# Low halves of a float16 split made from the SBUF rows with a scale factor, instead of from a scaled copy in PSUM

## What was changed

ACT no longer writes the scaled float32 copy of a slice into bank 6, and no longer waits for the low half of the slice before. DVE computes the low half as `y * scale - yh` from `y` in SBUF, in one instruction with two operations. The semaphore between the copy and the low half goes.

```diff
-        b_state, b_out, b_y, b_norm = bank[1], bank[4:6], bank[6], bank[7]
+        b_state, b_out, b_norm = bank[1], bank[4:6], bank[7]
...
-                    if u * NQ + q >= 1:
-                        act.wait_ge(yl_ready, u * NQ + q)
                     cols = slice(q * QW, (q + 1) * QW)
-                    nc.scalar.activation(b_y[:, :].rearrange("p (a w) -> p a w", w=QW), y[:, u % NG, :, cols], ACT.Copy,
-                                         scale=scale(u)).then_inc(ys_ready, 1)
                     nc.scalar.activation(yh[u % 2][:, :, cols], y[:, u % NG, :, cols], ACT.Copy,
                                          scale=scale(u)).then_inc(yh_ready, 1)
...
                 def low(u, q):
                     dve.wait_ge(yh_ready, u * NQ + q + 1)
                     cols = slice(q * QW, (q + 1) * QW)
-                    dve.wait_ge(ys_ready, u * NQ + q + 1)
-                    nc.vector.tensor_tensor(
-                        yl[u % 2][:, :, cols], b_y[:, :].rearrange("p (a w) -> p a w", w=QW),
-                        yh[u % 2][:, :, cols], ALU.subtract).then_inc(yl_ready, 1)
+                    nc.vector.scalar_tensor_tensor(
+                        out=yl[u % 2][:, :, cols], in0=y[:, u % NG, :, cols], scalar=scale(u), in1=yh[u % 2][:, :, cols],
+                        op0=ALU.mult, op1=ALU.subtract).then_inc(yl_ready, 1)
```

More of the change, by code:

```diff
@@ L170, in program @@
         scale_ready = sem("scale_ready")
-        ys_ready = sem("ys_ready")
         yh_ready = sem("yh_ready")
```

## The program it belongs to

```python
def reference(X, Wp, bp, Wf, bf, w_gate, w_up, w_down):   # X: (4, 2048, 256)
    xp = (einsum('btd,de->bte', X, Wp) + bp).reshape(B, T, 4, D)
    f = (sine_positional_encoding(T, D) @ Wf + bf).reshape(T, 3, D)
    # both padded with zeros to length L = 2T
    y = xp[:, :, 0, :]
    for i in range(3):
        conv = irfft(rfft(y, axis=1) * rfft(f, axis=0)[None, :, i, :], n=L, axis=1)
        y = conv * xp[:, :, i + 1, :]
    x = layernorm(X + y[:, :T, :])
    h = silu(x @ wg.T) * (x @ wu.T)        # hidden width 768, int32 weights / 127
    return layernorm(x + h @ wd.T)
```

## Where the time went without the edit

| | us |
|---|---|
| median of 3 runs (751.05 to 753.83) | 753.18 |
| profiled execution, device time | 753.14 |
| its span in the trace | 751.3 |
| TensorE matmul (PE) busy | 727.7 (97%) |
| DVE busy | 551.1 (73%) |
| ACT busy | 487.8 (65%) |
| GpSimd (POOL) busy | 420.6 (56%) |

### Profiler output for the unedited kernel

How to read it: one execution, slowest core, us unless ns; L and a number is a source line. 1 busy time by engine, 2 the same in 40 slices (tenths; PEclk the granted TensorE clock), 3 DMA queues, 4 the chain that set the end, 5 groups by cost and what they waited for, 6 DMA issues and landing times.

```text
span 751.3 us, 16076 instructions
## 1 busy us (share of the span) xinstructions
PE 727.7 (97%) x5936; PEld 546.2 (73%) x5936; DVE 551.1 (73%) x1083; ACT 487.8 (65%) x962; POOL 420.6 (56%) x483
## 2 busy tenths in 40 slices
PE   6999999999899999999999999999999999999995
PEld 5878878888678888888887888645665566555663
DVE  4898778777678888888887888856666565665644
ACT  3445554444368888888887665566677777677753
POOL 3445554444234444444434443988888878888653
PEclk9999999999999999999999999999999999999998
DMA  8659858999799998999999997633445344442312
GB/s 295 204 190 301 287 190 281 320 321 317 253 298 263 257 265 249 272 268 268 258 261 250 311 271 234 227 57 70 100 104 122 85 92 106 110 116 57 71 51 76
DMA packets 193676, 152.69 MB, mean 203 GB/s; under 512 B 35776, under 2 KB 177216, under 8 KB 193344
## 3 DMA queue, kind: packets, MB, share of 16 engines
q1 hardware_dynamic: 191744, 146.36, 68.0%
q10 hardware_dynamic: 1856, 5.31, 2.1%
HBM read 109.45 MB, written 34.34 MB: 191 GB/s over the span
## 4 chain that ended last, share of the span: by engine, by line
PE 83%; DMA 6%; DVE 3%; POOL 3%; issue 2%; ACT 2%; SPq 0%; POOLq 0%; DVEq 0%; ACTq 0%
PE bank L399 21%; PE bank L475 20%; PE bank L455 16%; PE bank L496 10%; PE bank L412 6%; DMA toep<-filter_rows 4%; PE bank L433 3%; PE bank L434 3%; PE bank L435 3%; POOL x L240 1%; POOL y L1054 1%; DMA gates<-toep 1%; DMA xr<-in_X 1%; PE bank L512 1%; DVE wfx L847 1%
## 5 line engine op out<-in xcount | busy, mean ns | idle before, releaser
L1054 POOL TENSOR_TENSOR y<-y,gate 128x512 f32<-128x512 f32 (+1 forms) x108 | 123.9, 1158 | 163.6 <-DVE y L860 147.6
L399 PE MATMUL bank<-wps,xs 128*128 128x512 f32 x768 | 183.6, 398 | 8.3 <-DVE wps L793 7.2
L455 PE MATMUL bank<-prod,ei 128*128 128x256 f32 x720 | 185.9, 381 | 0.0
L399 PEld LDWEIGHTS bank<-wps,xs 128*128 128x128 f32 x768 | 144.8, 191 | 39.9 <-POOL xs L1081 7.8
L835 DVE TENSOR_TENSOR prod<-bank,wfx 128x512 f32<-128x512 f32 x180 | 124.3, 690 | 36.7 <-PE bank L412 36.4
L1081 POOL TENSOR_TENSOR xs<-xt,xs 128x256 fp32r<-128x256 f32 x128 | 93.5, 741 | 101.8 <-ACT xs L610 101.8
L475 PE MATMUL bank<-xh,wq 128*128 128x512 f16 x384 | 145.8, 380 | 1.1 <-DVE hf L918 0.7
L475 PE MATMUL bank<-xl,wq 128*128 128x512 f16 x384 | 145.7, 379 | 0.0
L1073 POOL TENSOR_TENSOR hl<-hf,hh 128x512 f16<-128x512 f32 x95 | 110.5, 1166 | 54.3 <-ACT hh L674 54.3
L455 PEld LDWEIGHTS bank<-prod,ei 128*128 128x128 f32 x720 | 123.0, 191 | 11.2
L639 ACT ACTIVATE y<-bank,iscl 128x512 f32<-128x512 f32 x96 | 65.9, 687 | 84.8 <-PE bank L435 84.5
(11 more groups left out here) (82 smaller groups left out, 1218.9 us busy)
## 6 DMA issues: line engine op xcount, KB each, us to landing
toep<-filter_rows SPq DMA_DIRECT2D x43, 1024.0 KB, 7.7
gate<-gates SPq DMA_DIRECT2D x48, 512.0 KB, 4.2
xt<-in_XT SPq DMA_DIRECT2D x31, 512.0 KB, 5.0
gates<-st SPq DMA_DIRECT2D x24, 512.0 KB, 4.0
gates<-toep SPq DMA_DIRECT2D x24, 512.0 KB, 4.0
xr<-in_X SPq DMA_DIRECT2D x16, 512.0 KB, 4.7
out_x<-oo SPq DMA_DIRECT2D x15, 512.0 KB, 3.2
toep<-filter_rows SPq DMA_DIRECT2D x10, 512.0 KB, 6.2
```

The source lines that it names most:

```text
L399: mm = pe.matmul(b_proj[n % PBK][:, :], xs[:, n % XSS, hx, k, :], wps[:, hw, k, p * 512:(p + 1) * 512], start=(k == 0 and q == 0), stop=(k ...
L455: mm = pe.matmul(b_out[m % 2][:, half * W:(half + 1) * W], ei[:, h, e0 * P:(e0 + 1) * P], prod[:, n % 3, h, :], start=(h == 0), stop=(h == 1))
L1054: nc.gpsimd.tensor_tensor(y[:, u % NG, a:a + count, :], y[:, u % NG, a:a + count, :], gate[:, a:a + count, :], ALU.mult).then_inc(gated, 1)
```

## Expected

TensorE was taken to set the pace where the change acts, with DVE's increase hidden. Gains of 0.7 us at the hand-over and 1 us in waits for products sum to 1.7 us, giving 751.5 us, range 748.6 to 754.6.

## On the chip

The edit cost 0.6% of the run time.

| | before | after |
|---|---|---|
| median, us | 752.43 (7 runs, 750.85 to 753.95) | 757.49 (7 runs, 755.80 to 759.83) |
| ratio to before | | 1.006, 95% interval 1.004 to 1.0079 |
| span of the profiled execution, us | 751.3 | 757.4 |
| DVE busy, us | 551.1 | 581.2 |
| ACT busy, us | 487.8 | 428.6 |

The change makes the kernel 5.1 us slower (the interval is 3.0 to 5.9 us). The two profiled executions differ by 6.1 us in span, since the one after lies high among its seven. ACT lost 59 us of work and DVE's busy time grew by 30, with the same number of instructions on DVE (1083).

The account below looks back on a forecast made before the run.

Parts of the forecast that it names:

- TensorE sets the pace in the units, and ACT's copy is off the path: From 320 to 390 us TensorE is busy all 70.00 us, DVE 60.48, ACT 58.57; the 682 ns scaled copy is off that path.
- The new low half takes 690 to 740 ns: DVE's low half, 687 ns in the old form, was put at 690 to 740 ns: at worst 5 us more over 96.
- DVE has room for 0.4 us more per low half, so the increase stays hidden: From 320 to 390 us DVE idles 9.5 us for about 21 low halves, 0.4 us each, hiding the longer low half.
- A gain of 0.7 us at the hand-over from projection to the units, and about 1 us in waits for products: TensorE's chain at the hand-over loses 0.7 us; weight loads' 8.6 us of waits for products shrink by perhaps 1 us.
- The strongest way to the other side: Two-source SBUF low half beside GpSimd takes 0.9 us or more, products come late at TensorE: 758 us; chance of slower 0.07.

## Review

### Why the prediction was wrong

The forecast was a small gain, to 751.5 us (748.6 to 754.6); measured were 757.49 us after 752.43. In the words used here, ACT makes the float16 high half of a slice and DVE the low half. DVE also makes a product for TensorE in each of the 16 steps of a unit. In every second step its gather adds a result in PSUM to the rows in SBUF, and GpSimd then multiplies these rows.

**TensorE sets the pace in the units, and ACT's copy is off the path: right for the kernel before.** With ACT's copy and wait taken out alone the kernel took 753.0 us beside 752.84.

**The new low half takes 690 to 740 ns: this is the step that failed.** It was sized from a like instruction with two SBUF sources in the feed-forward stage (1024 elements, 1243 ns) and from the gather (742 ns). That holds while GpSimd is idle: 25 of the 96 low halves took 0.73 to 0.75 us. But 71 began while a GpSimd instruction ran, and those took 1.21 us on average. The mean was 1091 ns, and DVE's low halves took 104.7 us in all, where 96 at 687 ns are 66. The main cause of the 5.1 us is this stall of DVE behind GpSimd: with GpSimd's multiply cut to 16 of 256 columns the changed kernel took 752.08 us and its low half 745 ns, while the kernel before with the same cut took 752.23.

The change moved the low half's first source from PSUM to SBUF, so that both sources lie in SBUF. Low halves that began under a GpSimd instruction ended 0.54 to 0.55 us after it, all 71 of them. It is the sources that matter, and not the form with two operations or its scale factor: the gather is of the same form with one source in PSUM, and the 15 gathers of the changed kernel that began under a GpSimd instruction took 0.74 us.

The Trainium skill, page "SBUF — State Buffer", section "Who interferes with whom", states that a DVE instruction with two SBUF inputs contends with a GpSimd instruction that reads SBUF, as its second input comes through a read interface that the two share; the page's section "Summary: rules for kernel authors" adds that the one issued second is blocked until the first has finished. The trace agrees, with the same 0.54 to 0.55 us after GpSimd's end however early in the multiply the low half began. GpSimd's multiply reads and writes SBUF, and these runs don't tell the two apart.

The trace of the kernel before showed the stall already, once. Of the 15 instructions from which the new low half was sized, 14 began with GpSimd idle and took 1.23 us. One began under a GpSimd instruction and took 1.48 (DVE, then GpSimd):

```profile
508.42 1.48 DVE L910 SCALAR_TENSOR_TENSOR xln<-x1n,xhn 128x1024 f16<-128x1024 f32 x1 [0.20 <-ACT xhn L664]
```

```profile
507.66 1.16 POOL L1073 TENSOR_TENSOR hl<-hf,hh 128x512 f16<-128x512 f32 x1
```

The other hint was the order of the work: the gather releases GpSimd's 1.28 us, and the low half begins one product, 0.6 us, behind the gather. So most low halves had to meet GpSimd's multiply.

**DVE has room for 0.4 us more per low half, so the increase stays hidden: the room was real, but too small.** The low half grew by 0.40 us on average, but in the steady steps by 1.35 - 0.69 = 0.66. A pair of steps holds a low half, a gather and two products, and where nothing waits the next instruction begins 0.60 us after a low half or a product and 0.68 after a gather: 0.60 + 0.60 + 0.68 + 0.60 = 2.48 us, so DVE had 0.62 free of 3.10. Stalled, the pair took 1.28 + 0.60 + 0.68 + 0.60 = 3.16 us with no idle time, and DVE set the pace instead of TensorE. That is 0.06 us more a pair. Eight times that is near the 0.51 us that a unit lost, 24.57 instead of 24.06, but the loss isn't made up so. Measured from the start of a unit, its second low half, the first that is stalled, puts the kernel 0.30 us behind, and the next four 0.06 each. At the seventh, which isn't stalled, it gets back 0.34, and the eighth, at 0.97 us, costs 0.30 again: 0.51 in all. A mean over the stretch shows none of this.

**A gain of 0.7 us at the hand-over from projection to the units, and about 1 us in waits for products: not shown.** TensorE's one wait for a low half at the hand-over was 2.1 us in the trace before and 1.5 after. But TensorE's idle gaps from 196 to 207 us come to 2.3 us in the trace before, 2.5 after, and 1.6 in the kernel before with GpSimd's multiply cut short, so that one execution of each doesn't show a gain. With ACT's copy and wait taken out alone, the weight loads still waited 8.6 us for products, exactly as before. With the gathers moved in the kernel before they waited 12.6: these waits follow DVE's order and not ACT's lateness. In time the sum was nil.

**The strongest way to the other side named the right cause**, a two-source SBUF read beside GpSimd's work at 0.9 us or more, giving 758 us; 757.49 was measured. With a chance of 0.07 for a slower kernel it had been given far too little weight. That its time came out so near is partly luck: it took a delay of 50 ns for each of some 100 low halves, where the delays were 0.30 us at two low halves of a unit, 0.06 at four, and a gain at one.

### What to carry to other kernels

When a change moves a DVE operand from PSUM to SBUF and leaves the instruction with two SBUF sources, look at what GpSimd does at the moment when it runs: here an instruction of 742 ns took 1.21 us on average when GpSimd was multiplying in SBUF, and a copy that looked like waste on ACT was what kept the two apart. When you size a new instruction from a like one, look at its longest duration and at what ran beside it, and not only at its mean. And work removed from an engine with idle time is worth nothing until a run shows otherwise: 59 us less on ACT gave 753.0 us against 752.84.

### What the runs showed of the hardware

- DVE behind GpSimd stands still; it isn't slowed in proportion. Low halves of 0.74 us that began while a GpSimd instruction ran ended 0.54 to 0.55 us after it, whether they took 0.84 or 1.64 us in all. This agrees with the Trainium skill, "SBUF — State Buffer", "Who interferes with whom".
- It works in both directions. In the changed kernel the 9 GpSimd multiplies of 512 elements that began during a low half took 1.74 us on average, the other 75 took 1.28; of those with 256 elements, 10 began during a low half and took 1.19 us, the other 14 took 0.73. In the kernel before, the 11 multiplies that began during a low half took no longer than the others. In this timeline of the changed kernel the low half is undisturbed, and the multiply that begins 0.14 us after it is held up:

```profile
351.07 0.75 DVE L863 SCALAR_TENSOR_TENSOR yl<-y,scl,yh 128x512 f16<-128x512 f32 x1
```

```profile
351.21 1.74 POOL L1048 TENSOR_TENSOR y<-y,gate 128x512 f32<-128x512 f32 x1 [1.89 <-DVE y L855]
```

- With one source in PSUM there is no stall: in the kernel before, 80 low halves that began under a running GpSimd instruction took 0.687 us and the 16 others 0.681. Its 71 products that did so took 0.69 us like the rest. The gather stayed at 0.74 us in every kernel.
- Undisturbed, the two-operation form with a float32 and a float16 source in SBUF and strided pieces of 32 elements takes 0.74 us for 512 elements, 0.06 more than the subtraction with a PSUM source. The next instruction can begin 0.66 us after its start, and 0.60 after that of the subtraction.
